# Late weight slabs placed over other tiles of h and loaded earlier, last sums in halves, one store issued by ScalarE

### What is the reference?

```python
def _layernorm(x, axis=-1, eps=1e-5):
    m = jnp.mean(x, axis=axis, keepdims=True)
    v = jnp.var(x, axis=axis, keepdims=True)
    return (x - m) / jnp.sqrt(v + eps)
...
        h = jax.nn.gelu(jnp.einsum('lne,he->lnh', x, proj1) + proj1_bias, approximate=False)
        out = jnp.einsum('lnh,eh->lne', h, proj2) + proj2_bias
...
    x = _layernorm(x + _L0_attn_ref(x, ...), axis=-1)
    x = _layernorm(x + _L0_ffn_ref(x, L0_ffn_proj1, L0_ffn_proj1_bias, L0_ffn_proj2, L0_ffn_proj2_bias, L0_ffn_gate_w), axis=-1)
    return x
```

### Which lines change?

The four late slabs lie over `hid[8]` to `hid[15]` instead of `hid[16]` to `hid[23]`, and the fourth part of the output row blocks (`r2[3]`) changes places with them. GpSimd issues the late loads behind slab 57 of the product, under a wait for `pe_p2` of 52, ahead of slabs 58 and 59; before, they stood behind slab 59 under a wait for 54. The last row block of the last pass is summed in two parts: slabs 0 to 7 in its bank with 512 columns, which VectorE adds to x1 early, and slabs 8 to 15 in halves of 256 columns in banks 0 and 1, with an add and statistics for each half. ScalarE applies the norm to columns 0 to 511 alone and issues their store itself; VectorE takes columns 512 to 1023 over.

```diff
@@ -123,7 +123,7 @@
 
         bo_bc = sbuf("bo_bc", [128, 2048], F32)
         ident_sb = sbuf("ident_sb", [128, 128], BF16)
-        ln_st = [sbuf(f"ln_st{i}", [128, 24], F32) for i in range(8)]
+        ln_st = [sbuf(f"ln_st{i}", [128, 24 if i < 7 else 30], F32) for i in range(8)]
         ln_mv = [sbuf(f"ln_mv{i}", [128, 2], F32) for i in range(8)]
         ln_cols = sbuf("ln_cols", [128, 24], F32)
         ln_sd, ln_rs, ln_nm = [[ln_cols[:, k * 8 + i:k * 8 + i + 1] for i in range(8)]
@@ -154,11 +154,11 @@
 
         r2a = [X[:, 8192 + i * 1024:9216 + i * 1024].bitcast(F32) for i in range(8)]
 
-        p2_late = [H[:, 16384 + i * 2048:16384 + (i + 1) * 2048] for i in range(4)]
+        p2_late = [H[:, 8192 + i * 2048:8192 + (i + 1) * 2048] for i in range(4)]
         r2 = [[H[:, i * 1024:(i + 1) * 1024].bitcast(F32) for i in range(8)],
               [X[:, i * 1024:(i + 1) * 1024].bitcast(F32) for i in range(8)],
               [X[:, 8192 + i * 1024:9216 + i * 1024].bitcast(F32) for i in range(8)],
-              [H[:, 8192 + i * 1024:9216 + i * 1024].bitcast(F32) for i in range(8)]]
+              [H[:, 16384 + i * 1024:17408 + i * 1024].bitcast(F32) for i in range(8)]]
         consts_sb = sbuf("consts_sb", [128, 72], F32)
         helix_sb, bq2_sb, bk2_sb, spiral_bc = [consts_sb[:, i * 16:(i + 1) * 16]
                                                for i in range(4)]
@@ -221,6 +221,7 @@
         pe_sc, pe_av, pe_den = sem("pe_sc"), sem("pe_av"), sem("pe_den")
         pe_wo, pe_tr = sem("pe_wo"), sem("pe_tr")
         pe_f1, pe_p2, pe_f2 = sem("pe_f1"), sem("pe_p2"), sem("pe_f2")
+        pe_last = sem("pe_last")
 
         a_trig, a_k, a_q = sem("a_trig"), sem("a_k"), sem("a_q")
         a_ksq, a_qsq, a_exp = sem("a_ksq"), sem("a_qsq"), sem("a_exp")
@@ -338,13 +339,11 @@
                 if s < 4:
                     e.wait_ge(d_r2, 25 + s)
                     x1_load(28 + s)
-                e.wait_ge(d_out, s + 1)
+                e.wait_ge(d_out, 2 * s + 1)
                 e.dma_start(out=out[rows, 1536:2048], in_=r2[3][s]).then_inc(s_out, 16)
-                e.wait_ge(a_out, 2 * s + 1)
-                e.dma_start(out=out[rows, 0:512], in_=r2[0][s]).then_inc(s_out, 16)
                 e.wait_ge(g_out, s + 1)
                 e.dma_start(out=out[rows, 1024:1536], in_=r2[2][s]).then_inc(s_out, 16)
-                e.wait_ge(a_out, 2 * s + 2)
+                e.wait_ge(d_out, 2 * s + 2)
                 e.dma_start(out=out[rows, 512:1024], in_=r2[1][s]).then_inc(s_out, 16)
             e.wait_ge(s_out, 512)
 
@@ -412,10 +411,11 @@
                 else:
                     e.wait_ge(pe_p2, n - 5)
                 slab(G_P2 + n, p2n[n // 16][n % 16])
-            e.wait_ge(pe_p2, 54)
-            for i in range(4):
-                e.dma_start(out=p2_late[i], in_=p2n[3][12 + i],
-                            max_dma_last_dim=8192).then_inc(s_wl[i], 16)
+                if n == 57:
+
+                    e.wait_ge(pe_p2, 52)
+                    for i in range(4):
+                        load(p2_late[i], p2n[3][12 + i], s_wl[i])
             for s in range(8):
                 e.wait_ge(d_nm2, s + 1)
                 e.tensor_scalar(r2[2][s], r2[2][s], ln_rs[s][:], ln_nm[s][:],
@@ -774,16 +774,30 @@
                                     t.wait_ge(s_wl[sl - 12], 16)
                                 else:
                                     t.wait_ge(s_w[ring(g)], ring_full(g))
+                            if p == 3 and s == 7 and sl >= 8:
+                                continue
                             w = p2_late[sl - 12] if p == 3 and sl >= 12 else wslab[ring(g)]
                             for i in range(4):
                                 k = sl * 4 + i
                                 ins = t.matmul(bank[s], hid[k][:, half(s, 128)],
                                                w[:, half(i, 512)],
-                                               start=(k == 0), stop=(k == 63))
+                                               start=(k == 0),
+                                               stop=(k == (31 if p == 3 and s == 7 else 63)))
                             if s == 7:
                                 ins.then_inc(pe_p2, 1)
                             elif sl == 15:
                                 ins.then_inc(pe_f2, 1)
+
+            for hf in range(2):
+                t.wait_ge(d_r2, 25 + hf)
+                for sl in range(8, 16):
+                    w = p2_late[sl - 12] if sl >= 12 else wslab[ring(G_P2 + 48 + sl)]
+                    for i in range(4):
+                        k = sl * 4 + i
+                        o = i * 512 + hf * 256
+                        ins = t.matmul(bank[hf][:, 0:256], hid[k][:, half(7, 128)],
+                                       w[:, o:o + 256], start=(k == 32), stop=(k == 63))
+                ins.then_inc(pe_last, 1)
 
 
         @block.scalar
@@ -916,9 +930,11 @@
                 a.activation(out=ln_sd[s][:], in_=ln_mv[s][:, 1:2], func=AF.Sqrt,
                              bias=eps_sb[:]).then_inc(a_sd2, 1)
                 a.wait_ge(d_nm2, s + 1)
-                for c in range(2):
-                    a.activation(out=r2[c][s], in_=r2[c][s], func=AF.Identity,
-                                 scale=ln_rs[s][:], bias=ln_nm[s][:]).then_inc(a_out, 1)
+                a.activation(out=r2[0][s], in_=r2[0][s], func=AF.Identity,
+                             scale=ln_rs[s][:], bias=ln_nm[s][:]).then_inc(a_out, 1)
+                a.wait_ge(a_out, s + 1)
+                a.dma_start(out=out[s * 128:(s + 1) * 128, 0:512],
+                            in_=r2[0][s]).then_inc(s_out, 16)
 
 
         @block.vector
@@ -1050,7 +1066,7 @@
                     v.drain()
                     v.bn_stats(ln_st[s][:, c * 6:(c + 1) * 6], xb[s % 3][:, half(c, 512)])
                 v.drain()
-                v.bn_aggr(ln_mv[s][:], ln_st[s][:]).then_inc(d_mv1, 1)
+                v.bn_aggr(ln_mv[s][:], ln_st[s][:, 0:24]).then_inc(d_mv1, 1)
                 v.wait_ge(a_sd1, s + 1)
                 v.reciprocal(ln_rs[s][:], ln_sd[s][:])
                 v.drain()
@@ -1076,15 +1092,26 @@
                         for k in range(4):
                             add_b2(n + k)
                         v.drain()
-                    if s < 7:
-                        v.wait_ge(pe_f2, 7 * p + s + 1)
+                    if p == 3 and s == 5:
+                        v.wait_ge(pe_p2, 56)
+                        v.tensor_add(r_p[7], bank[7], x1ld[3])
+                    if p == 3 and s == 7:
+                        for hf in range(2):
+                            cs = half(hf, 256)
+                            v.wait_ge(pe_last, hf + 1)
+                            v.tensor_add(r_p[7][:, cs], bank[hf][:, 0:256], r_p[7][:, cs])
+                            v.drain()
+                            v.bn_stats(ln_st[7][:, 18 + hf * 6:24 + hf * 6], r_p[7][:, cs])
                     else:
-                        v.wait_ge(pe_p2, 16 * p + 16)
-                    if p == 2 and s == 0:
-                        v.wait_ge(s_r2w, 128)
-                    v.tensor_add(r_p[s], bank[s], x1ld[n % 4]).then_inc(d_r2, 1)
-                    v.drain()
-                    v.bn_stats(ln_st[s][:, p * 6:(p + 1) * 6], r_p[s])
+                        if s < 7:
+                            v.wait_ge(pe_f2, 7 * p + s + 1)
+                        else:
+                            v.wait_ge(pe_p2, 16 * p + 16)
+                        if p == 2 and s == 0:
+                            v.wait_ge(s_r2w, 128)
+                        v.tensor_add(r_p[s], bank[s], x1ld[n % 4]).then_inc(d_r2, 1)
+                        v.drain()
+                        v.bn_stats(ln_st[s][:, p * 6:(p + 1) * 6], r_p[s])
                     if p == 3:
                         if s == 0:
                             v.wait_ge(s_r2r, 128)
@@ -1097,8 +1124,9 @@
                                                ln_rs[s][:], ALU.mult,
                                                ALU.mult).then_inc(d_nm2, 1)
                         v.drain()
-                        v.tensor_scalar(r2[3][s], r2[3][s], ln_rs[s][:], ln_nm[s][:],
-                                        ALU.mult, ALU.add).then_inc(d_out, 1)
+                        for c in (3, 1):
+                            v.tensor_scalar(r2[c][s], r2[c][s], ln_rs[s][:], ln_nm[s][:],
+                                            ALU.mult, ALU.add).then_inc(d_out, 1)
 
     return nc
```

### What did one profiled run look like?

The page is one execution under the profiler, slowest core; times in us unless marked ns, Lnnn a source line. Parts: engine busy times, 40 slices in busy tenths (PEclk is TensorE's granted clock), DMA queues, the critical chain, the costliest instruction groups (busy, mean ns, idle before and its releaser), DMA issues.

```text
span 1849.2 us, 22329 instructions; the slowest of 8 cores (1843.6 to 1849.2 us)
## 1 busy us (share of the span) xinstructions
PE 1804.0 (98%) x8344; PEld 820.7 (44%) x8512; DVE 674.8 (36%) x766; ACT 556.5 (30%) x561; POOL 143.6 (8%) x252
## 2 busy tenths in 40 slices
PE   6999999999999999999999999999999999999998
PEld 2444444444444444434444444444444444444443
DVE  1156766666666766688630000000000030110313
ACT  1155555554555555672422111111110000000002
POOL 2000000000000010010000000000000000000011
PEclk9999999999999999999999999999999999999999
DMA  9835222423152213355546444444444374454665
GB/s 153 137 65 103 57 62 46 89 51 63 46 100 60 52 31 68 58 80 149 202 117 114 80 71 78 80 73 76 80 76 73 69 167 84 91 107 75 159 123 174
DMA packets 54392, 168.28 MB, mean 91 GB/s; under 512 B 6416, under 2 KB 6416, under 8 KB 51984
## 3 DMA queue, kind: packets, MB, share of 16 engines
q0 software_dynamic: 29952, 109.07, 35.7%
q1 hardware_dynamic: 24336, 57.78, 9.6%
HBM read 248.61 MB, written 27.26 MB: 149 GB/s over the span
## 4 chain that ended last, share of the span: by engine, by line
PE 94%; DMA 3%; issue 1%; ACT 1%; DVE 0%; POOL 0%; DVEq 0%; ACTq 0%; POOLq 0%
PE ps L780 23%; PE ps L753 22%; PE ps L436 12%; PE ps L428 12%; PE ps L432 6%; PE ps L582 6%; PE ps L629 6%; PE ps L710 4%; PE ps L602 1%; DMA W<-wvc 1%; DMA H<-p2n 1%; PE ps L727 1%; PE ps L592 1%; DMA W<-p1t 1%; PE ps L673 0%
## 5 line engine op out<-in xcount | busy, mean ns | idle before, releaser
L780 PE MATMUL ps<-W,H 128*128 128x512 bf16 x1882 | 413.5, 379 | 2.0
L753 PE MATMUL ps<-X,W 128*128 128x512 bf16 x1882 | 412.6, 379 | 2.0
L856 ACT ACTIVATE X<-ps,neg_b 128x1024 bf16<-128x1024 f32 x256 | 284.6, 1113 | 272.1 <-PE ps L629 252.7
L1021 DVE TENSOR_TENSOR X<-X 128x1024 f32<-128x1024 f32 x224 | 274.4, 1225 | 195.0 <-ACT X L856 183.5
L753 PEld LDWEIGHTS ps<-X,W 128*128 128x128 bf16 x1920 | 187.9, 98 | 226.5
L780 PEld LDWEIGHTS ps<-W,H 128*128 128x128 bf16 x1920 | 187.9, 98 | 226.5
L1085 DVE TENSOR_TENSOR X<-ps,bo_bc 128x512 f32<-128x512 f32 x24 | 16.4, 685 | 686.6 <-PE ps L780 686.2
L436 PE MATMUL ps<-W,H 128*128 128x512 bf16 x1011 | 251.9, 384 | 6.6 <-DMA W<-wvc 5.0
L912 ACT ACTIVATE H<-ps,b_sb 128x1024 bf16<-128x1024 f32 x64 | 71.3, 1114 | 353.3 <-PE ps L753 347.5
L436 PEld LDWEIGHTS ps<-W,H 128*128 128x128 bf16 x1024 | 99.8, 100 | 127.0 <-issue 15.5
L582 PE MATMUL ps<-X,H 128*128 128x512 bf16 x497 | 149.7, 380 | 3.1 <-ACT X L832 1.2
(11 more groups left out here) (105 smaller groups left out, 998.6 us busy)
## 6 DMA issues: line engine op xcount, KB each, us to landing
W<-p1t POOLq DMA_DIRECT2D x64, 512.0 KB, 5.0
W<-p2n POOLq DMA_DIRECT2D x60, 512.0 KB, 6.7
H<-xtc POOLq DMA_DIRECT2D x16, 512.0 KB, 45.9
W<-wvc POOLq DMA_DIRECT2D x16, 512.0 KB, 13.1
W<-wqt POOLq DMA_DIRECT2D x16, 512.0 KB, 6.5
xpieces<-xn SPq DMA_DIRECT2D x32, 256.0 KB, 3.1
xbo_scr<-xpieces SPq DMA_DIRECT2D x32, 256.0 KB, 3.8
H<-xbo_scr SPq DMA_DIRECT2D x8, 1024.0 KB, 6.7
```

The costliest lines, as they stand in the source:

```text
L753: ins = t.matmul(bank[b0 + c], wslab[ring(ho)][:, half(i, 128)], X[:, i * 1024 + c * 512:i * 1024 + (c + 1) * 512], start=(i == 0), stop=( ...
L780: ins = t.matmul(bank[s], hid[k][:, half(s, 128)], w[:, half(i, 512)], start=(k == 0), stop=(k == 63))
L856: a.activation(out=pbuf[n % 3], in_=pair[turn(h, tc) % 2], func=AF.Exp, bias=neg_b[:, h:h + 1]).then_inc(a_exp, 1)
L1021: v.tensor_add(acc, acc, pbuf[n % 3]).then_inc(d_acc, 1)
```

### What were the times without the change?

| what | us |
|---|---|
| time, median of 3 runs | 1851.83 (1851.66 to 1853.61) |
| the profiled execution's own time | 1850.78 |
| span of its slowest core (core 2) | 1849.2 |
| spans of the other cores | 1843.6 to 1848.3 |
| TensorE busy, matmuls | 1804.0 (98%) |
| VectorE busy | 674.8 (36%) |
| ScalarE busy | 556.5 (30%) |
| GpSimd busy | 143.6 (8%) |

### What happened to the run time?

The edit hardly moved the run time (-0.24%).

| what | before | after |
|---|---|---|
| time, median (9 runs each), us | 1852.59 (1850.45 to 1853.76) | 1847.32 (1846.63 to 1848.41) |
| ratio after to before, 95% interval | | 0.9976 [0.9967, 0.9985] |
| the profiled execution's own time, us | 1850.78 | 1847.35 |
| span of its slowest core, us | 1849.2 (core 2) | 1845.8 (core 3) |
| spans of its other cores, us | 1843.6 to 1848.3 | 1841.6 to 1845.2 |

The change makes the kernel faster: the ratio is 4.4 us of 1852.6, and by its interval 2.8 to 6.1 us. The two medians differ by 5.3 us, which lies in that interval. Executions in the slow state, in which the cores of a die show a lower granted clock and take longer, are left out of every time and ratio in this document.

The account below looks back on a forecast made before the run. TensorE was taken as the bound, running matmuls back to back from the second FFN product's fourth pass; gains of 2.0 (late slabs), 0.5 (halves) and 0.4 us (stores), about 3 of 1851.8, gave 1848.9 us, range 1846.8 to 1851.6.

Parts of the forecast that it names:

- the sum: Forecast gains of 2.0, 0.5 and 0.4 us, about 3 us, taken from 1851.8 us to give 1848.9 us.
- the wait for the late slabs: In the second FFN product, TensorE idles 0.60 and 1.39 us for four late loads; every core must shed this.
- the ring's last two slabs: Slab loads of the second FFN product, now queued behind the late four; estimated to keep little slack, but some.
- removes 2.0 us: Gain claimed from issuing the four late loads one pair of slabs earlier, so TensorE no longer waits: 2.0 us.
- halves save 0.5 us: Behind the last matmul, add and statistics estimated at 0.42 us each on 256 columns instead of 0.69; 0.5 us removed.
- 256 columns hide their weight loads: In the last sums, half-width matmuls load weights twice as often; 66 ns per load should hide behind each matmul.
- the case that they don't: Half-width matmuls hide no weight load, at most 4.2 us; with 2.0 us of slab waiting, 1855.1 us; slower had chance 0.07.
- the stores give some 0.4 us: At the end, SyncE issues three stores instead of four, its last awaiting a second VectorE operation; some 0.4 us back.
- the 0.9 us forecast: Gain behind the last matmul: 0.5 us from add and statistics in halves, 0.4 us from the stores.
- the term of the wait: The 2.0 us that TensorE was to gain in the second FFN product by not waiting for late slabs.

Follow-up runs that it names:

- the tail alone: Changed kernel with the late slabs, their loads and `r2[3]` put back, so only last sums in halves and final stores differ from before; ratio 0.9995, median 1852.05 us.

### Why was the prediction right, and where its size was off?

The main cause of the measured outcome is the earlier load of the four late slabs. With that part alone the kernel took 0.9976 of the time of before (interval 0.9967 to 0.9986), 4.4 us, which is the ratio of the whole change; by the medians it is 4.3 us of 5.3. With the late slabs in the new place but loaded at the old time the ratio was 1.0000 (0.9991 to 1.0009): what counts is the time of the loads. They now fill a stretch from about 1764 to 1771 us in which the DMA engines of the slowest core stood still, and no core waits for them.

The forecast was 1848.9 us and the measured 1847.32 us lie inside its range (1846.8 to 1851.6), near the fast end. The outcome, 0.24% faster by the ratio, belongs to the class that was given a chance of 0.27 (faster by over 0.2%), and not to the one called likeliest (within 0.2%, 0.66). Part of the closeness is luck: beside the changed kernel the one before took 1852.59 us and not the 1851.83 us that the sum started from, so the forecast gain of 2.9 us stands against 4.4 us by the ratio or 5.3 us by the medians.

- **That the wait for the late slabs would go, on every core: right.** All eight cores of the profile of before had this wait (0.4 to 2.8 us in total), none after.
- **That the ring's last two slabs, behind the late four, keep little slack, but some: right.** They held up no core, but on the slowest one the last of them landed at 1784.6 us and its first matmul began at about 1785.1; with the earlier loads alone the slowest core had some 0.2 us left. The loads start 13.8 us earlier by the forecast, but the last in the queue has hardly any of that to spare.
- **That this removes 2.0 us: the mis-sized term.** Measured alone, the earlier loads gave 4.4 us. The 2.0 us were read on the slowest core of one execution, which was a quick one: its slowest span was 1849.2 us, and of the 23 executions timed beside the experiments none was below that, with a median of 1850.8 and up to 1852.6. In two other profiles with the loads at the old time, the core that ended last lost 3.0 and 3.6 us to these waits, and 1.4 and 1.7 us more in matmuls that ran while the granted clock of TensorE was at half, right behind them. With earlier loads the median span of the slowest core fell by 4.1 us and that of the fastest by 1.6 us, so the gain was larger on the core that sets the time than on the one that ends first.
- **That halves save 0.5 us behind the last matmul: right.** The add and the statistics took 0.42 and 0.43 us on 256 columns instead of 0.69 each; from the end of the last matmul to the next step of the norm 1.09 us instead of 1.64.
- **That 256 columns hide their weight loads: right.** 64 matmuls took 7.00 us, 109 ns each, against 6.91 us for 32 of 512 columns; 0.1 us was lost, and not the 4.2 us that the forecast priced for the case that they don't. The Trainium skill, page "TensorE: Matmul & The Clock Gate", section "Back-to-back issue gap", gives two spacings: an isolated gap of N/2.4 + 2.5 ns, by which 256 columns come to an estimated 109 ns, with which this trace agrees, and a sustained 131 ns for 512 columns, with which it does not: 32 of them took 6.91 us, 216 ns each.
- **That the stores give some 0.4 us, no more: too large a term.** From the last matmul to the end of the last store's issue the slowest cores took 4.52 us instead of 5.30; without the 0.55 us of the halves 0.2 us is left. To the end of the span they took 7.8 us instead of 8.2, and the median of the eight cores 7.6 instead of 8.2, no more than the halves alone explain. SyncE's last store now waits for a second VectorE scaling, which took 0.92 us where the first took 0.55. The Trainium skill, page "DMA: Bandwidth & Descriptors", section "Issuing engines are not separate DMA queues", says that issuing on more engines saves only the time of the issue; the trace agrees, as 0.2 us is less than the 0.39 us that SyncE took to issue this store before.
- **The sum.** With the tail alone the kernel took 0.9995 of the time (0.9985 to 1.0005), too little to be told from none by timing; the traces before and after put it at 0.4 us to the end of the span and 0.8 us to the last store's issue on the slowest cores, a little under the 0.9 us forecast. About 3 us were forecast and 4.4 us (2.8 to 6.1) measured; the shortfall is in the term of the wait.

### What carries over to other kernels?

Before a wait is priced from one profile, look at it on every core and ask how the profiled execution stands among the timed ones: here the core that ended last in one quick execution showed 2 us of a cost that came to 5.3 us on the last core of another profile. A load whose buffer is free earlier, and which can run while the DMA engines stand still, is worth moving even when its wait looks small: on 3 of the 24 cores with the loads at the old time the waits were followed by a lower clock as well. Look then at what queues behind the moved load: here the next one landed 0.5 us before it was needed. Once the work behind the last matmul is a chain of short steps, cutting it brings tenths of a microsecond.

### What did the runs show of the hardware that was not expected?

Two or three waits of 0.7 to 1.6 us, with four matmuls between them, were followed by a fall of TensorE's granted clock to its lower level (1.2 instead of 2.4 GHz): on three of the 24 cores in the three profiles with the loads at the old time (0.50 in slices of 1 us), for some 3 us, at a cost of 1.4 to 1.7 us each. Other cores with as much waiting kept the full clock in the same stretch: one with 3.2 us in two waits beside two that fell with 3.0, and all eight of the profile of before, four of which had 2.0 to 2.8 us. So the sum of the waits doesn't decide it, and what does was not found. None of the 16 cores profiled with earlier loads lost the clock there. How often it happens in executions without a profile was not measured, so how the 4.4 us divide between waiting and clock stays open.

Without the wait for late slabs, another one shows on the core that ends last: in the profile after, TensorE stood 1.1 us for a bank that VectorE had not yet added, behind a load of x1 that took 12.23 us from 1499 us on, in a stage that the change doesn't touch; with the earlier loads alone the slowest core had 1.6 us of that kind. What makes these loads slow was not tried.
